# Attention and a mixture of experts on one core: token weights stored in two parts, and what runs between the two halves

## The chip, the cores and the metric

The kernel runs on one core of a Trainium2 chip. The metric is the device time of one execution in microseconds (us); lower is better. The kernel before takes 1068.06 us, the median of three runs (1067.65 to 1069.13).

## The reference, cut to what matters

A cross attention over 2048 tokens of 256 numbers (keys from 1601 context rows and the tokens themselves) is added to the tokens. Then every token is normalised, a router picks 2 of 8 experts for it, and the two experts' outputs, weighted, are added:

```python
    x = x + _L0_xattn_ref(ctx_768, _layernorm(x, axis=-1), ...)
    x = x + _L0_ffn_ref(_layernorm(x, axis=-1), router_w, w13, w2)
    # in _L0_ffn_ref:
    logits = jnp.einsum('bsh,eh->bse', x, router_w)
    probs = jax.nn.softmax(logits, axis=-1)
    weights, indices = jax.lax.top_k(probs, K)                       # K = 2
    weights = weights / (weights.sum(axis=-1, keepdims=True) + 1e-06)
    h13 = jnp.einsum('bsh,ehi->bsei', x, w13)
    gate, up = jnp.split(h13, 2, axis=-1)
    y = jnp.einsum('bsei,eih->bseh', _silu(gate) * up, w2)
    y_sel = jnp.take_along_axis(y, indices[..., None], axis=2)
    return (y_sel * weights[..., None]).sum(axis=2)
```

## The kernel before, in words

**Three stages.** A prologue makes keys, values and queries (to about 165 us). Attention follows in 16 units (4 heads by 4 blocks of 512 tokens), to about 800 us; in its pauses SP, ACT and GpSimd split the experts' weights into a high and a low part and store them to `wsp_d`. Then comes the routing (800 to 841 us), and last the experts (841 us to the end).

**The routing.** The 2048 tokens are 16 tiles of 128. The first 11 (`NA`, slice `A_`) have their two experts picked and their shares computed during the last attention unit (`ahead`, line 1090). The last 5 (`B_`) follow once attention is done. A token-expert pair gets a place in a list that is sorted by expert and cut into 39 blocks (`NBLK`) of 128 rows, each of one expert. VectorE (DVE) builds the list in a chain of small operations, lines 1164 to 1208: `top2`, the counts, `ranks`, then the marks `mov1` and `mov` (which block a pair lies in, lines 1180 to 1184), `shares(B_, 2)` (line 1185, eight operations from line 1058 on, which give the token weights `wd`), the marks `ohr` (which row of the block, `rows`, line 1082), then 32 small matmuls of TensorE (PE, line 1491) that turn marks into a table, and from it `gidx` (rows to gather, line 1196), `sidx` (rows to scatter to) and `eid` (experts of the blocks). The marks are bfloat16 but are made from float32 operands (`iot`, `rr`, `blk`, `til`).

**The gathered rows.** A row of `xln_d` in main memory holds a normalised token (256 numbers) and its 8 weights. ACT stores all weights in one transfer once both parts are ready (line 798): 2048 pieces of 32 bytes. GpSimd (POOL) waits for `gidx`, for `rows_out` (SP's word that all rows and the pad are stored) and for that store (lines 538 to 540), and then gathers block after block.

**The experts.** In step s POOL gathers block s and scatters block s-3, adding its rows to the output (lines 542 to 580). Before a scatter, a number of `sidx` is copied to `ring_s` (line 566). A scatter waits until the one before it has landed. PE, in `ffn` (line 1510), does for block s-1 the 12 matmuls of gate and up (lines 1501 to 1503), then transposes block s, then multiplies block s-2 by its second matrix. So block s must have been gathered before the output of block s-2 is made.

**The weights of the experts.** `load_w(e, half)` (line 376) brings 1.5 MB of expert e to SBUF, on SP's queue. Order: 0 and 1 in the last attention unit; 5 and 2 at its end; then, after `rows_out`, 4 and 3 (lines 420 to 424); SP then waits for the first two gathers (`g_in0`, `g_in1`, line 428) and loads 6 and 7. `w_in` tells PE how many experts are there.

The order on each engine is the program's; semaphores do the rest.

Of the kernel before, what the change touches and what calls it, by code (L numbers as in the profile page):

```python
# [6 lines left out]
BF16 = mybir.dt.bfloat16  # L7
# [6 lines left out]
P = 128  # L14
# [9 lines left out]
QB = 4  # L24
# [100 lines left out]
def build(nc, x, ctx_in, mask, ln_x_g, ln_x_b, ln_l_g, ln_l_b, qn_g, kn_g, w_lat, w_ctx, wo_t, bo,  # L125
# [7 lines left out]
    def sb(name, shape, dt=F32, at=stack):  # L133
        return at.enter_context(nc.sbuf_tensor(name, shape, dt))
# [4 lines left out]
    with stack:  # L139
# [59 lines left out]
        iot = sb("iot", [P, P], at=t2)  # L199
        til_i = sb("til_i", [P, 2 * NT], I32, at=t2)  # L200
        til = sb("til", [P, 2 * NT], at=t2)
# [26 lines left out]
        rr = sb("rr", [P, 2, NT], at=t2)  # L228
# [5 lines left out]
        blk = sb("blk", [P, 2 * NT], at=t2)  # L234
# [94 lines left out]
        def _(sp):  # L329
# [78 lines left out]
            sp.wait_ge(sem("ox"), 16 * NF)  # L408
            sp.wait_ge(sem("ol"), 16 * NF)
            sp.wait_ge(sem("ox_t"), 16 * QB)  # L410
            sp.wait_ge(sem("ol_t"), 16 * QB)
            sp.wait_ge(sem("pad_out"), 16)
            sp.sem_inc(sem("rows_out"), 1)


# [3 lines left out]

            load_w(4, 0)  # L420
# [4 lines left out]
            arrived(0)  # L425
            arrived(1)
            for k in range(2):
                sp.wait_ge(sem(f"g_in{k}"), 16)
            sp.wait_ge(sem("routed"), 1)
            for e in range(6, E):  # L430
                for half in range(2):
                    load_w(e, half)
# [5 lines left out]
        def _(pool):  # L438
# [60 lines left out]
            def constants():  # L499
# [12 lines left out]
                pool.tensor_copy(iot[:], iot_i[:]).then_inc(sem("iot"), 1)  # L512
                pool.tensor_copy(til[:], til_i[:]).then_inc(sem("consts"), 1)
# [23 lines left out]

            pool.wait_ge(sem("gidx"), 1)
            pool.wait_ge(sem("rows_out"), 1)
            pool.wait_ge(sem("wd_out"), 16)  # L540
# [18 lines left out]
            def scatter(s):  # L559
                if s.i is None and s.v == 0:  # L560
                    pool.wait_ge(sem("routed"), 1)
                pool.wait_ge(sem("ysb"), s.v + 1)
                if not (s.i is None and s.off < 2):
                    pool.wait_ge(sem(f"add{s.par}"), 16 * s.half)
                held()
                pool.tensor_copy(ring_s[:, s.par:s.par + 1], sidx[:, bass.ds(s.v, 1)]).then_inc(sem("rs"), 1)  # L566
                pool.wait_ge(sem("rs"), s.v + 1)
# [4 lines left out]
                pool.indirect_dma_start(out, bass.IndirectOffsetOnAxis(ap=ring_s[:, s.par:s.par + 1], axis=0),  # L572
# [15 lines left out]
        def _(act):  # L588
# [149 lines left out]

            def unit(w):
# [31 lines left out]
                if not w.last:  # L771
                    c_row(v, w.next_h % 2)

# [23 lines left out]
            act.wait_ge(sem("wd"), 2)  # L797
            act.dma_start(xln_d[:, DIM:DIM + E].rearrange("(t p) e -> p t e", p=P), wd[:]).then_inc(sem("wd_out"), 16)
# [26 lines left out]
        def _(dve):  # L825
# [256 lines left out]
            def rows(sl, k):  # L1082
                m = sl.stop - sl.start
                dve.tensor_tensor(ohr[:, k, sl, :], iot[:].unsqueeze(1).to_broadcast([P, m, P]),
                                  rr[:, k, sl].unsqueeze(2).to_broadcast([P, m, P]), ALU.is_equal)\
                    .then_inc(sem("ohr"), 1)
# [3 lines left out]
            def ahead(p):  # L1090

                if p == TOP_A_AT:
                    dve.wait_ge(sem("consts"), 6)
# [78 lines left out]
            link(dve.tensor_reduce(bst[:], below[:], AX, ALU.add))  # L1172
            ranks(B_, bR[:, 0, 0:NR * E], 2)
# [4 lines left out]
            link(dve.tensor_reduce(blk[:], pflat, AX, ALU.add))  # L1178
            link(dve.tensor_tensor(blk[:], blk[:], qb[:].rearrange("p k t -> p (k t)"), ALU.add))
            link(dve.tensor_tensor(mov1[:], iot[:, 0:NBLK].unsqueeze(1).to_broadcast([P, R, NBLK]),  # L1180
# [4 lines left out]
            shares(B_, 2)  # L1185
# [61 lines left out]
        def _(pe):  # L1247
# [236 lines left out]
            last.then_inc(sem("rk_mm"), 1)  # L1484
            pe.wait_ge(sem("mov"), 2)
# [9 lines left out]
            last.then_inc(sem("tab_mm"), 1)  # L1495

# [117 lines left out]
```

## Time and profile before

| | us |
|---|---|
| median of three runs | 1068.06 (1067.65 to 1069.13) |
| the profiled execution's own time | 1068.87 |
| its span, first to last instruction | 1066.1 |
| PE busy | 957.3 (90% of the span) |
| DVE busy | 711.4 (67%) |
| POOL busy | 567.5 (53%) |
| ACT busy | 484.2 (45%) |
| granted clock of PE, mean over the span | 0.962 |

Shares are of the whole span. The granted clock is told as a share of full speed: 1.00 is 2.4 GHz, 0.50 is 1.2 GHz. Of 40 equal slices of the span, PE is busy for less than half only in the first, and in the 31st and 32nd (800 to 853 us), where its granted clock is lower too.

### The profile page before, as it was taken

To read this page: it belongs to the slowest core of one execution; us is meant where nothing else is said; L and a number is where in the kernel's file an instruction comes from. 1 tells how busy PE (TensorE), PEld (TensorE's weight loads), DVE (VectorE), ACT (ScalarE), POOL (GpSimd) and SP (SyncE) were. 2 spreads that over 40 slices of the span, in tenths; PEclk is the share of its full clock that TensorE was granted. 3 is DMA by queue.
4 is the path that set the end of the run, shared out by engine and by line. 5 is a ranking of instruction groups with operands and counts; after the bars stand their busy time and mean duration, and the time that the engine had idled before them with its cause. 6 is when DMAs were issued, how large, how long until landed. Compare 5 with 4: busy or idle time off the path is not lost.

```text
span 1066.1 us, 15449 instructions
## 1 busy us (share of the span) xinstructions
PE 957.3 (90%) x4544; PEld 622.9 (58%) x4545; DVE 711.4 (67%) x1418; ACT 484.2 (45%) x752; POOL 567.5 (53%) x437
## 2 busy tenths in 40 slices
PE   2699869999999999999999999999994299999994
PEld 1565535556555556556556656556544278888883
DVE  3889886776786776786776776776787244444542
ACT  0456625545555455555555655655552022332321
POOL 5130016776677666676766676676600145556552
PEclk9899968999999999999999999999997599999998
DMA  6010021121122221221222122121439753333332
GB/s 184 20 46 15 0 94 55 53 72 60 60 69 66 70 69 61 73 70 65 69 71 65 65 80 65 60 85 55 160 134 367 275 193 55 50 55 50 51 54 25
DMA packets 70610, 87.49 MB, mean 82 GB/s; under 512 B 12603, under 2 KB 66812, under 8 KB 68508
## 3 DMA queue, kind: packets, MB, share of 16 engines
q1 hardware_dynamic: 52046, 70.73, 18.8%
q0 software_dynamic: 7488, 10.39, 6.1%
q10 hardware_dynamic: 11022, 5.71, 1.9%
q8 instruction: 27, 0.44, 0.2%
q14 instruction: 27, 0.22, 0.1%
HBM read 50.03 MB, written 36.77 MB: 81 GB/s over the span
## 4 chain that ended last, share of the span: by engine, by line
PE 70%; DVE 6%; issue 4%; DMA 3%; ACT 2%; ACTq 0%; POOL 0%; POOLq 0%; DVEq 0%
PE bPV L1400 20%; PE bM L1320 10%; PE bS L1389 9%; PE bS L1390 8%; DVE mpart L972 2%; PE bG L1501 2%; PE bH L1518 2%; PE bY L1501 2%; PE bG L1503 2%; PE bG L1502 2%; PE bY L1503 2%; PE bY L1502 2%; PE bU L1503 2%; PE bU L1501 2%; PE bU L1502 2%
## 5 line engine op out<-in xcount | busy, mean ns | idle before, releaser
L972 DVE TENSOR_REDUCE mpart<-bM 128x1 f32<-128x464 f32 x492 | 295.4, 634 | 126.3 <-PE bM L1320 124.8
L492 POOL TENSOR_TENSOR acc_p<-acc_p,PT 128x1024 f32<-128x1024 f32 x120 | 302.6, 2521 | 104.2 <-ACT PT L751 100.7
L751 ACT ACTIVATE PT<-bS 128x1024 f32<-128x1024 f32 (+1 forms) x240 | 237.5, 997 | 199.8 <-PE bS L1390 171.4
L1400 PE MATMUL bPV<-PT,V 128*64 128x512 f32 x928 | 230.6, 604 | 0.0
L1389 PE MATMUL bS<-QQ,S 128*128 128x512 f32 x464 | 189.8, 409 | 3.2 <-ACT PT L751 0.8
L1320 PE MATMUL bM<-S,QQ 128*128 128x464 f32 x492 | 174.4, 414 | 11.5 <-DVE mpart L972 6.3
L1390 PE MATMUL bS<-QQ,S 128*128 128x512 f32 x464 | 183.8, 396 | 0.0
L1320 PEld LDWEIGHTS bM<-S,QQ 128*128 128x128 f32 x492 | 84.9, 191 | 94.9 <-DVE mpart L972 70.2
L496 POOL TENSOR_TENSOR wraw<-wraw,whi 128x256 fp32r<-128x256 f32 x96 | 85.2, 888 | 69.3 <-ACT whi L712 69.3
L1389 PEld LDWEIGHTS bS<-QQ,S 128*128 128x128 f32 x464 | 87.9, 190 | 55.0 <-issue 26.0
L1400 PEld LDWEIGHTS bPV<-PT,V 128*64 128x64 f32 x928 | 58.7, 136 | 104.4 <-issue 92.9
L1390 PEld LDWEIGHTS bS<-QQ,S 128*128 128x128 f32 x464 | 87.9, 189 | 14.2
L1004 DVE TENSOR_TENSOR acc_d<-acc_d,PT 128x1024 f32<-128x1024 f32 (+1 forms) x58 | 89.4, 1542 | 0.8
L492 POOL TENSOR_TENSOR acc_p<-PT 128x1024 f32<-128x1024 f32 x15 | 38.4, 2557 | 86.0 <-ACT PT L751 86.0
L572 POOL DMA_INDIRECT out<-ysb,ring_s x39 | 62.3, 1598 | 39.0 <-POOL ring_s L566 33.0
L712 ACT CAST whi<-wraw 128x256 fp32r<-128x256 f32 x96 | 38.5, 402 | 81.3 <-DMA wraw<-w 78.1
L1221 DVE TENSOR_TENSOR hs<-hs,bU 128x512 f32<-128x512 f32 x39 | 26.8, 688 | 64.8 <-PE bU L1503 64.8
L806 ACT CAST hTe<-bH 128x512 fp32r<-128x512 f32 x39 | 22.9, 586 | 68.3 <-PE bH L1518 68.3
L555 POOL DMA_INDIRECT xg<-xln_d,gidx x5 | 5.1, 1020 | 84.5 <-issue 75.3
L555 POOL DMA_INDIRECT xg<-xln_d,ring_g x34 | 34.3, 1009 | 27.1 <-POOL ring_g L551 25.5
L1501 PE MATMUL bY<-W,hTe 128*128 x156 | 47.2, 303 | 1.5 <-DVE hTe L1215 1.5
L818 ACT CAST xTe<-bXe 128x256 fp32r<-128x256 f32 x39 | 14.6, 373 | 68.1 <-PE bXe L1539 68.1
(232 smaller groups left out, 1480.9 us busy)
## 6 DMA issues: line engine op xcount, KB each, us to landing
W<-wsp_d SPq DMA_DIRECT2D x16, 1536.0 KB, 10.5
wraw<-w SPq DMA_DIRECT2D x96, 128.0 KB, 2.4
wsp_d<-whi SPq DMA_DIRECT2D x96, 128.0 KB, 2.4
wsp_d<-wraw SPq DMA_DIRECT2D x96, 128.0 KB, 1.7
V<-x SPq DMA_DIRECT2D x1, 2048.0 KB, 13.1
xb_d<-xbs SPq DMA_DIRECT2D x16, 128.0 KB, 1.7
x<-xb_d ACTq DMA_DIRECT2D x12, 128.0 KB, 2.0
out<-x ACTq DMA_DIRECT2D x12, 128.0 KB, 1.8
```

The lines of the kernel that those rows point to most:

```text
L492: pool.tensor_tensor(acc_p[:], one, PT[:, q % NPT, :, :], ALU.add).then_inc(sem("z_p"), 1)
L496: pool.tensor_tensor(wraw[:, n % 2, :].bitcast(F32R), wraw[:, n % 2, :], whi[:, n % 2, :].bitcast(F32), ALU.subtract).then_inc(sem("wsplit ...
L751: act.activation(PT[:, p % NPT, 0:n, :], bS[(w.h + p) % 2][:, 0:n, :], ACT.Exp).then_inc(sem("exp"), 1)
L972: dve.tensor_reduce(mpart[:, i, g:g + 1], banks[k % len(banks)][:, 0:PIECE], AX, ALU.max)\
L1004: dve.tensor_tensor(acc_d[:, 0:m, :], one, PT[:, q % NPT, 0:m, :], ALU.add).then_inc(sem("z_d"), 1)
L1320: pe.matmul(banks[k % len(banks)][:, 0:PIECE], Q2[:, h % 2, i * P:(i + 1) * P], S2[:, h, g * PIECE:(g + 1) * PIECE], start=True, stop=True ...
L1389: pe.matmul(bS[sl][:, b, :], S1[:, h, c * P:(c + 1) * P], Q1[:, h % 2, :], start=True, stop=False)
L1390: last = pe.matmul(bS[sl][:, b, :], S2[:, h, c * P:(c + 1) * P], Q2[:, h % 2, :], start=False, stop=True)
L1400: last = pe.matmul(bPV[b * D:(b + 1) * D, 0, :], V[:, c, h * D:(h + 1) * D], PT[:, p % NPT, b, :], start=c < 2, stop=c >= NK - 2, skip_gro ...
L1501: pe.matmul(out_ap, st_hi, w[:, s, 0, lo:lo + n], start=first, stop=False)
L1502: pe.matmul(out_ap, st_lo, w[:, s, 0, lo:lo + n], start=False, stop=False)
L1503: return pe.matmul(out_ap, st_hi, w[:, s, 1, lo:lo + n], start=False, stop=last_)
```

## The change

- The weights of tiles 0 to 10 (`A_`) are stored by ACT at the end of the last attention unit, those of tiles 11 to 15 (`B_`) when ready (`wd_store`).
- The shares of `B_` move to POOL (`shares_b`); DVE keeps a sum (`den`) and a reciprocal of them.
- POOL waits, before the first gather, for the stored token rows (`ol`, `ol_t`) and both stores of weights; the waits for the rows of the output and its pad move to the first scatter. `rows_out` goes.
- SP waits for experts 0 and 1, and for the first two gathers, before it loads experts 4 and 3, and then 6 and 7.
- The marks' operands become bfloat16: `iotb`, `til`, `rr`, `blk`.
- Scatters with a fixed number (blocks 0, 1, 36, 37 and 38) read `sidx` without the copy to `ring_s`.
- PE gets 12 matmuls (128x128 by 512 columns) ahead of the table's, and 14 behind them, that write to banks that nobody reads.

```diff
+        iotb = sb("iotb", [P, P], BF16, at=t2)
         til_i = sb("til_i", [P, 2 * NT], I32, at=t2)
-        til = sb("til", [P, 2 * NT], at=t2)
+        til = sb("til", [P, 2 * NT], BF16, at=t2)
...
+        rr = sb("rr", [P, 2, NT], BF16, at=t2)
...
-        blk = sb("blk", [P, 2 * NT], at=t2)
+        ball = sb("ball", [P, 2 * NT], at=t2)
+        blk = sb("blk", [P, 2 * NT], BF16, at=t2)
...
             load_w(2, 0)
             load_w(2, 1)
...
-            sp.wait_ge(sem("ox"), 16 * NF)
-            sp.wait_ge(sem("ol"), 16 * NF)
-            sp.wait_ge(sem("ox_t"), 16 * QB)
-            sp.wait_ge(sem("ol_t"), 16 * QB)
-            sp.wait_ge(sem("pad_out"), 16)
-            sp.sem_inc(sem("rows_out"), 1)
...
+            arrived(0)
+            arrived(1)
+            for k in range(2):
+                sp.wait_ge(sem(f"g_in{k}"), 16)
+            sp.wait_ge(sem("ox_t"), 16 * QB)
             load_w(4, 0)
             load_w(4, 1)
             sp.wait_ge(sem("r_sh"), 4)
             load_w(3, 0)
             load_w(3, 1)
-            arrived(0)
-            arrived(1)
-            for k in range(2):
-                sp.wait_ge(sem(f"g_in{k}"), 16)
             sp.wait_ge(sem("routed"), 1)
+            sp.wait_ge(sem("pad_out"), 16)
             for e in range(6, E):
                 for half in range(2):
                     load_w(e, half)
...
+                pool.tensor_copy(iotb[:], iot_i[:]).then_inc(sem("consts"), 1)
                 pool.tensor_copy(til[:], til_i[:]).then_inc(sem("consts"), 1)
...
+            def shares_b():
+
+                sl, n = slice(NA, NT), NR
+                pool.wait_ge(sem("den"), 1)
+                pool.tensor_scalar(den[:, sl], den[:, sl], 1e-6, 1.0, ALU.mult, ALU.add).then_inc(sem("den"), 1)
+                pool.wait_ge(sem("den"), 2)
+                pool.tensor_tensor(den[:, sl], den[:, sl], ex[:, sl, E], ALU.add).then_inc(sem("den"), 1)
+                pool.wait_ge(sem("den"), 4)
+                pool.tensor_tensor(wgt[:, 1, sl], wgt[:, 0, sl], ex[:, sl, E], ALU.mult).then_inc(sem("p_wd"), 1)
+                pool.tensor_tensor(wd[:, sl, :], oh[:, 0, sl, :], wgt[:, 0, sl].unsqueeze(2).to_broadcast([P, n, E]),
+                                   ALU.mult).then_inc(sem("p_wd"), 1)
+                pool.wait_ge(sem("p_wd"), 2)
+                pool.tensor_tensor(rb[:, sl, :], oh[:, 1, sl, :], wgt[:, 1, sl].unsqueeze(2).to_broadcast([P, n, E]),
+                                   ALU.mult).then_inc(sem("p_wd"), 1)
+                pool.wait_ge(sem("p_wd"), 3)
+                pool.tensor_tensor(wd[:, sl, :], wd[:, sl, :], rb[:, sl, :], ALU.add).then_inc(sem("wd"), 1)
+
+            shares_b()
+            pool.wait_ge(sem("ol"), 16 * (NT - QB))
+            pool.wait_ge(sem("ol_t"), 16 * QB)
+            pool.wait_ge(sem("wd_out"), 32)
             pool.wait_ge(sem("gidx"), 1)
-            pool.wait_ge(sem("rows_out"), 1)
-            pool.wait_ge(sem("wd_out"), 16)
...
             def scatter(s):
...
                     pool.wait_ge(sem("routed"), 1)
+                    pool.wait_ge(sem("ox"), 16 * (NT - QB))
+                    pool.wait_ge(sem("ox_t"), 16 * QB)
+                    pool.wait_ge(sem("pad_out"), 16)
...
-                held()
-                pool.tensor_copy(ring_s[:, s.par:s.par + 1], sidx[:, bass.ds(s.v, 1)]).then_inc(sem("rs"), 1)
-                pool.wait_ge(sem("rs"), s.v + 1)
+                if s.i is None:
+                    rows = sidx[:, s.v:s.v + 1]
+                else:
+                    held()
+                    pool.tensor_copy(ring_s[:, s.par:s.par + 1], sidx[:, bass.ds(s.v, 1)]).then_inc(sem("rs"), 1)
+                    pool.wait_ge(sem("rs"), s.v + 4 - RING_FROM)
+                    rows = ring_s[:, s.par:s.par + 1]
...
                 held()
-                pool.indirect_dma_start(out, bass.IndirectOffsetOnAxis(ap=ring_s[:, s.par:s.par + 1], axis=0),
+                pool.indirect_dma_start(out, bass.IndirectOffsetOnAxis(ap=rows, axis=0),
...
+            def wd_store(lo, hi, n):
+
+                act.wait_ge(sem("wd"), n)
+                act.dma_start(xln_d[lo * P:hi * P, DIM:DIM + E].rearrange("(t p) e -> p t e", p=P), wd[:, lo:hi, :])\
+                    .then_inc(sem("wd_out"), 16)
...
                 if not w.last:
                     c_row(v, w.next_h % 2)
+                else:
+                    wd_store(0, NA, 1)
...
-            act.wait_ge(sem("wd"), 2)
-            act.dma_start(xln_d[:, DIM:DIM + E].rearrange("(t p) e -> p t e", p=P), wd[:]).then_inc(sem("wd_out"), 16)
+            wd_store(NA, NT, 2)
...
-                dve.tensor_tensor(ohr[:, k, sl, :], iot[:].unsqueeze(1).to_broadcast([P, m, P]),
+                dve.tensor_tensor(ohr[:, k, sl, :], iotb[:].unsqueeze(1).to_broadcast([P, m, P]),
...
-                    dve.wait_ge(sem("consts"), 6)
+                    dve.wait_ge(sem("consts"), 7)
...
             link(dve.tensor_reduce(bst[:], below[:], AX, ALU.add))
+            dve.wait_ge(sem("r_ex"), 2)
+            dve.tensor_reduce(den[:, B_], ex[:, B_, 0:E], AX, ALU.add).then_inc(sem("den"), 1)
             ranks(B_, bR[:, 0, 0:NR * E], 2)
...
-            link(dve.tensor_reduce(blk[:], pflat, AX, ALU.add))
-            link(dve.tensor_tensor(blk[:], blk[:], qb[:].rearrange("p k t -> p (k t)"), ALU.add))
-            link(dve.tensor_tensor(mov1[:], iot[:, 0:NBLK].unsqueeze(1).to_broadcast([P, R, NBLK]),
+            link(dve.tensor_reduce(ball[:], pflat, AX, ALU.add))
+            link(dve.tensor_tensor(blk[:], ball[:], qb[:].rearrange("p k t -> p (k t)"), ALU.add))
+            dve.wait_ge(sem("den"), 3)
+            dve.reciprocal(wgt[:, 0, B_], den[:, B_]).then_inc(sem("den"), 1)
+            link(dve.tensor_tensor(mov1[:], iotb[:, 0:NBLK].unsqueeze(1).to_broadcast([P, R, NBLK]),
                                    blk[:].unsqueeze(2).to_broadcast([P, R, NBLK]), ALU.is_equal))
             dve.tensor_tensor(mov[:, :, 0, :], mov1[:], til[:].unsqueeze(2).to_broadcast([P, R, NBLK]), ALU.mult)\
                 .then_inc(sem("mov"), 1)
             dve.tensor_scalar(mov[:, :, 1, :], mov1[:], row[:, 0:1], None, ALU.mult).then_inc(sem("mov"), 1)
-            shares(B_, 2)
             rows(B_, 0)
             rows(B_, 1)
...
             last.then_inc(sem("rk_mm"), 1)
+
+            def extra(n, b):
+
+                for _ in range(n):
+                    pe.matmul(b[:, 0, :], W[:, SLOT, 0, 0:P], W[:, SLOT, 0, 0:512], start=True, stop=True)
+
+            pe.wait_ge(sem("w_in"), 1)
+            extra(12, bFX[0])
             pe.wait_ge(sem("mov"), 2)
...
             last.then_inc(sem("tab_mm"), 1)
+            extra(14, bFX[1])
```

## Rows read from the trace of the kernel before

**Rows 1.** Chain that ended last, 820 to 846 us: start, duration, what.

```profile
826.19 14.18 DMA xln_d<-wd
...
841.38 3.02 DMA xg<-xln_d,gidx
```

**Rows 2.** Busy time by stretch: PE, PEld, DVE, ACT, POOL, then PEclk, DMA share, GB/s.

```profile
826.00:846.00 20.00, 1.71 (x15) 0.95 (x13) 5.18 (x18) 0.81 (x2) 2.20 (x2) 0.50 0.68 258
...
850.00:852.00 2.00, 2.00 (x7) 1.27 (x5) 0.12 (x1) 0.00 (x0) 0.00 (x0) 0.59 1.03 435
```

**Rows 3.** Timeline 798 to 845 us: start, duration, engine, line, operation [idle before].

```profile
821.12 1.46 DVE L1180 TENSOR_TENSOR mov<-iot,blk 128x1248 bf16<-128x1248 f32 x1
...
822.61 1.46 DVE L1182 TENSOR_TENSOR mov<-mov,til 128x1248 bf16<-128x1248 bf16 x1
...
823.99 0.54 DVE L1184 TENSOR_SCALAR mov<-mov,row 128x1248 bf16<-128x1248 bf16 x1
...
824.44 0.18 DVE L1058 TENSOR_REDUCE den<-ex 128x5 f32<-128x40 f32 x1
...
826.07 1.55 DVE L1084 TENSOR_TENSOR ohr<-iot,rr 128x640 bf16<-128x640 f32 x2
...
824.58 1.61 PE L1491 MATMUL bR<-mov,ohr 128*128 128x78 bf16 x22 [7.24 <-DVE mov L1184]
...
829.15 0.18 DVE L1196 TENSOR_SCALAR gidx<-tok 128x39 int32<-128x39 f32 x1
```

**Rows 4.** Chain that ended last, 841 to 885 us.

```profile
846.32 0.79 PE bG L1501
...
847.11 0.43 PE bG L1502
...
859.68 6.57 DMA out<-ysb,ring_s
```

**Rows 5.** Timeline of POOL in the experts: scatters 1, 3 and 35.

```profile
867.06 1.59 POOL L572 DMA_INDIRECT out<-ysb,ring_s  x1 [2.18 <-DMA out<-ysb,ring_s]
...
877.78 1.59 POOL L572 DMA_INDIRECT out<-ysb,ring_s  x1 [2.02 <-DMA out<-ysb,ring_s]
...
1041.09 1.60 POOL L572 DMA_INDIRECT out<-ysb,ring_s  x1 [0.91 <-POOL ring_s L566]
```

**Rows 6.** Timeline 759 to 776 us, a small operation of POOL.

```profile
766.06 0.28 POOL L519 TENSOR_SCALAR thr<-iot 128x16 f32<-128x16 f32 x1
```

**Rows 7.** Line L496, whole span: nanoseconds of one, least, median, most.

```profile
L496 POOL TENSOR_TENSOR wraw<-wraw,whi x96: 719/734/1729, 140.4 to 760.8; 128x256 fp32r<-128x256 f32 x96
```

**Rows 8.** Line L402, whole span: landing of its stores of 128 rows.

```profile
DMA to landing us min/median/max: 1.9/2.3/3.0
```

**Rows 9.** Line L378, the two loads of expert 2, and their landing.

```profile
L378 SPq DMA_DIRECT2D W<-wsp_d x2: 453/456/458, 813.4 to 813.9; - x2
...
DMA to landing us min/median/max: 7.2/8.8/10.4
```

**Rows 10.** Timeline 759 to 776 us, DVE after the picks.

```profile
774.59 1.23 DVE L1004 TENSOR_TENSOR acc_d<-PT 128x1024 f32<-128x1024 f32 x1 [3.63 <-PE bT L1336]
```

**Rows 11.** Chain that ended last, 1040 to 1066 us.

```profile
1047.21 0.23 PE bU L1502
...
1049.14 0.50 DVE ysb L1240
...
1050.83 3.84 DMA out<-ysb,ring_s
...
1055.45 1.57 POOL out L572
```

**Rows 12.** Line L378, the four loads of experts 6 and 7, and their landing.

```profile
L378 SPq DMA_DIRECT2D W<-wsp_d x4: 319/425/807, 845.8 to 847.1; - x4
...
DMA to landing us min/median/max: 7.1/12.7/18.6
```

**Rows 13.** Line L555, the gather of block 3, issued at 854 us: its landing.

```profile
DMA to landing us min/median/max: 7.9/7.9/7.9
```

More of the change, by code:

```diff
@@ L227, in build @@
         qb = sb("qb", [P, 2, NT], at=t2)
-        rr = sb("rr", [P, 2, NT], at=t2)
+        rr = sb("rr", [P, 2, NT], BF16, at=t2)
         cmp8 = sb("cmp8", [P, E, NT], at=t2)
```

## The prediction

> **What bounds the kernel now.** I read the chain that ended last first. Between attention and experts it has one long piece that is no engine's: the store of the token weights takes 14.18 us to land, from 826.19 to 840.37, and 1.0 later POOL starts the first gather, at 841.38, which lands after 3.02 [rows 1]. Next the busy time by stretch: from 826 to 846 PE works for 1.71 of 20 us, and its granted clock is 0.50, the 1.2 GHz level [rows 2]. Then the timeline of the routing, for what the gathers could have waited for otherwise: `gidx` is written at 829.15 and 0.18 later done, so 11.0 us of the store's landing stand alone on the path [rows 3]. Last POOL in the experts' stage: scatter 0 at 859.68, scatter 1 at 867.06, scatter 3 at 877.78, scatter 35 at 1041.09; the last 32 steps take 5.10 each [rows 4, 5]. Nothing in the change touches that pace. So the stage to judge is 820 to 880 us, and the sum is: when does the first gather start, and how much of that is still there when the steps have reached 5.10.
>
> **First gather, the indices.** Eight DVE operations, from 824.44 to the marks at 826.07, leave this chain: 1.63. A reduction (0.18), a reciprocal of about that size and two gaps come back ahead of `mov1`: 0.41 [rows 3]. So `gidx` is done 1.22 earlier, at 828.1.
>
> The bfloat16 operands touch `mov1` and its product (1.46 each) and two `ohr` (1.55 together): 4.47 us on the path [rows 3]. Bounds: no gain, the price that they have now; and the ratio of the product with `row`, bfloat16 to bfloat16 in 0.54 where the others need 1.46 for as many elements, which would take 2.8 off. That one reads a single tensor; the others read two, one of them repeated for each element, and are nearer to themselves. I take no gain. The other way, DVE could be held up by the four POOL operations that now run beside it, 0.28 each [rows 6]: 1.1. So `gidx` at 828.1, between 825.3 and 829.2.
>
> The Trainium skill speaks against this part: in "Vector Engine (DVE) Microarchitecture Reference", section 5.1 Performance modes, an operation with two sources of 2 bytes, one of which reads one element again and again, ran at the single rate. By it `gidx` stays at 828.1; at the double rate that the same section gives where all steps are one, it would be at about 825.9. No row here has such an operation with all operands in bfloat16.
>
> **First gather, the weights.** On the new path the reciprocal ends where `mov1` starts, at 821.12 and 0.41 later, 821.5 [rows 3]; four POOL operations follow. At 0.28 each they end at 822.6 [rows 6]. POOL's split of an expert's weights takes 0.73, but 1.73 at worst [rows 7]; with that 1.0 added to each of the four it is 826.6. I take the middle, 824.6, as DVE works all the time but in short operations too.
>
> A rule of the Trainium skill bears on this ("SBUF — State Buffer", on the two sides of the memory): a GpSimd operation that reads SBUF and a VectorE operation with two inputs there exclude each other for a whole instruction. By it the late end, 826.6, is the right one, and the first gather is 1.7 later than I say below; that is one of the rivals.
>
> The store then has 640 pieces of the 2048. Low: 1.9, a store of 128 larger rows [rows 8]. High: the old store's rate, 14.18 x 640 / 2048 = 4.4. Expert 2's weights have landed by 813.9 + 10.4 = 824.3 [rows 9], and SP now issues no more until two gathers are in, so the DMA is quiet; I take the middle, 3.2. Weights stored: 827.8, between 824.5 and 831.0. The first gather starts 1.0 after the later of the two, at 829.1 (826.3 to 832.0), against 841.38: **12.3 us earlier** (9.4 to 15.1).
>
> **What costs nothing.** The store of the first 11 tiles, 1408 pieces, by the same rate 9.7 us, is issued as attention ends and has over 15 us until the second store. One more cast in POOL's constants delays the picks of the last attention unit; DVE sits idle for 3.63 after them [rows 10]. The 12 matmuls ahead of the table take 12 x 0.43 = 5.2 at the low clock, within the 7.24 for which PE waits for `mov` [rows 3, 4]. The waits taken from the gathers were met long before `gidx`. The loads of experts 4 and 3 come later, but their blocks are some 12 steps of 5.10 off.
>
> **The clock.** Block 0's 12 matmuls of gate and up start at 846.32 and are 0.43 apart; at full clock 0.23 [rows 4, 11]. The clock was 0.50 until late in 850 to 852 us, where its mean is 0.59 [rows 2], after some 5 us of matmuls without a pause. With 12 and 14 matmuls ahead of it, block 0 may start at 2.4 GHz: 12 x 0.20 = 2.4 gained. The 14 start about 0.7 ahead of `gidx`, at 827.4, and take 3.2 or 6.0, to 830.6 or 833.4; the first gather lands at 829.1 + 3.02 = 832.1. So at the low clock they hold block 0 up by 1.3. I take 2.4 less 0.5 for a late rise: **1.9** (-1.3 to 2.4).
>
> **The copies to `ring_s`.** In the tail, the block's output is ready at 1049.14 + 0.50, and its scatter starts at 1050.83, 1.19 later, with the copy. From a landing at 1050.83 + 3.84 to the next scatter, 1055.45, where the copy is done, it is 0.78 [rows 11]. So 0.4 goes for block 37 and as much for block 0; the last block's copy is hidden by that landing. **0.8.**
>
> **What is given back.** SP issued four loads from 845.8 to 847.1, 4.4 after the first gather's start; the last landed at 847.1 + 18.6 = 865.7, and from the first landing at 852.9 on it was 4.3 for each [rows 12]. Now eight come there: from 829.1 + 4.4 = 833.5, for 19.9 + 4 x 4.3 = 37 us, until about 870. Queued behind SP's wait are only those loads; POOL's gathers and scatters share the DMA engines with them. Scatter 0, in that load, took 6.57 to land [rows 4], against 3.84 [rows 11], and scatter 1 had to wait for it: a step of 7.38 in place of 5.10 [rows 5]. Before, scatters met the load for 6.0 us (859.68 to 865.7). Now scatter 0 is at 859.68 - 12.3 - 1.9 - 0.4 = 845.1, and they meet it for 25. Of 19 us more, 1 - 5.10 / 7.38 = 31% is lost: **-6.0**. Bounds: nothing, if the steps stay at 5.10; and 9.8, if a scatter is slowed as much as the one gather in full load, 7.9 against 3.02 [rows 1, 13]: 8.7 to land, a step of 9.5, 46% of 25 us, less the 1.9 of before.
>
> **Sum.** 12.3 + 1.9 + 0.8 - 6.0 = 9.0 us. The profiled execution (1068.87, span 1066.1) would come to 1059.9; it is 0.8 above the median of 1068.06, which becomes 1059.1.
>
> **Rivals.** *POOL's operations end late* (0.10): each of the four is stretched by the 1.0 of the worst row, as DVE works beside it without a pause. The weights are stored at 829.8 and the first gather starts at 830.8: 7.3, 1060.8. Against it, POOL's median operation shows no such stretch [rows 7]. The rule quoted above is this case. *The load hides* (0.18): PE works 5.1 of each 5.10, a scatter has slack of a step, and the steps hold their pace; for it speaks that between scatters 1 and 3 the old kernel made up part of its delay, against it the 2.18 that POOL waits at scatter 1 [rows 5]. Nothing is given back: 15.0, 1053.1. *The clock stays low* (0.13): the two pauses around the table are still there, and PE falls back to 1.2 GHz; block 0 gains nothing and waits for the 14: 5.8, 1062.3. *Full load on each scatter* (0.12): the bound of 9.8: 5.2, 1062.9. *Slower* (0.06): the chain of scatters, each waiting for the landing before it, in eight loads. Scatter 3 was at 877.78 and now is three steps behind 845.1; at 10.9 a step nothing is left. For 12.5 a scatter would need 11.7 to land: scatter 3 at 882.6, 4.8 later than before, less 0.4 at the end: 1072.5. The only scatter that was seen in the load took 6.57, which speaks against it; it was in the load for 6.0 of that. *No change* (0.05): the same chain at about 10.9 a step, or weights that land no earlier because POOL and DVE hold each other up and the first gather waits on. Then 1068.
>
> **How the numbers follow.** My forecast has 0.36. Twice the uncertainty of the runs, 0.2% or 2.1 us, is about what a measurement can tell from no change. Faster than that are the forecast and the first four rivals, 0.89; within it 0.05; slower 0.06. The range reaches from the case in which the load hides, 1053.0, to the low clock and the full load together, 12.3 - 1.3 + 0.8 - 9.8 = 2.0, 1066.0.
>
> **What would show it.** In the new profile: the first gather at 829, behind a second store of some 3 us; `mov1` still at 1.46; block 0's matmuls 0.23 apart; eight loads that last until about 870; steps between scatters of 7 us until then and 5.10 after. Wrong would be: a first gather later than 832, scatters at 5.10 from the start, matmuls at 0.43, or steps beyond 9.

## The result, and the profile after

The kernel after takes 1065.54 us, the median of 20 executions (1063.71 to 1068.37), against 1068.15 for the kernel before beside it: a ratio of 0.9979, 95% interval 0.9972 to 0.9985, so 1.6 to 3.0 us faster. The forecast was 9.0 us faster. The profiled execution took 1064.43 us with a span of 1062.7; the one of before had 1068.87 and 1066.1.

The change does what it was forecast to do as far as the first scatter. The chain that ended last (start, duration, what):

```profile
829.24 3.11 DMA xg<-xln_d,gidx
...
834.51 0.23 PE bG L1544
...
845.04 10.28 DMA out<-ysb,sidx
...
858.73 9.70 DMA xg<-xln_d,ring_g
```

Set against [rows 1] and [rows 4]: the first gather starts 12.14 earlier, scatter 0 starts 14.64 earlier (859.68 to 845.04), and block 0's matmuls are 0.23 apart in place of 0.43. But scatter 0, which landed in 6.57, now needs 10.28, and a gather beside it 9.70.

The timeline of the routing shows what sets the first gather now:

```profile
817.03 4.49 PE L1522 MATMUL bFX<-W 128*128 128x512 f32 x12
...
821.19 1.42 DVE L1214 TENSOR_TENSOR mov<-iotb,blk 128x1248 bf16<-128x1248 bf16 x1
821.35 1.32 POOL L543 TENSOR_TENSOR wgt<-wgt,ex 128x5 f32<-128x5 f32 x1 [2.38 <-DVE wgt L1213]
822.63 0.25 POOL L544 TENSOR_TENSOR wd<-oh,wgt 128x40 f32<-128x40 f32 x1
822.64 1.56 DVE L1216 TENSOR_TENSOR mov<-mov,til 128x1248 bf16<-128x1248 bf16 x1
822.96 1.35 POOL L547 TENSOR_TENSOR rb<-oh,wgt 128x40 f32<-128x40 f32 x1
...
824.39 0.39 POOL L550 TENSOR_TENSOR wd<-wd,rb 128x40 f32<-128x40 f32 x1
824.57 1.62 DVE L1114 TENSOR_TENSOR ohr<-iotb,rr 128x640 bf16<-128x640 bf16 x2
...
826.88 5.15 PE L1522 MATMUL bFX<-W 128*128 128x512 f32 x14
827.72 0.18 DVE L1229 TENSOR_SCALAR gidx<-tok 128x39 int32<-128x39 f32 x1
```

The second store of the weights (line L765, from 820 us on: its issue and its landing):

```profile
L765 ACTq DMA_DIRECT2D xln_d<-wd x1: 373/373/373, 824.8 to 824.8; - x1
...
DMA to landing us min/median/max: 1.9/1.9/1.9
```

It is in at 826.7, ahead of `gidx` at 827.9. So the first gather now waits for the indices, the other end of [rows 3], and no longer for the store.

Then the lead goes. The timeline of POOL, its scatters (start, duration, what, idle before and what ended it):

```profile
845.04 1.64 POOL L595 DMA_INDIRECT out<-ysb,sidx  x1 [4.89 <-issue]
856.14 1.60 POOL L595 DMA_INDIRECT out<-ysb,sidx  x1 [8.16 <-DMA out<-ysb,sidx]
867.54 1.60 POOL L595 DMA_INDIRECT out<-ysb,ring_s  x1 [6.65 <-DMA out<-ysb,sidx]
873.84 1.60 POOL L595 DMA_INDIRECT out<-ysb,ring_s  x1 [0.91 <-POOL ring_s L588]
...
1037.22 1.60 POOL L595 DMA_INDIRECT out<-ysb,ring_s  x1 [0.92 <-POOL ring_s L588]
1041.94 1.56 POOL L595 DMA_INDIRECT out<-ysb,sidx  x1 [3.12 <-DMA out<-ysb,ring_s]
1047.55 1.54 POOL L595 DMA_INDIRECT out<-ysb,sidx  x1 [4.05 <-DMA out<-ysb,sidx]
```

Against [rows 4] and [rows 5], the lead is 14.64 at scatter 0, 10.92 at scatter 1, 3.94 at scatter 3, and still 3.87 at scatter 35. POOL stands 8.16 and 6.65 us ahead of scatters 1 and 2, waiting for the scatter before to land. So 10.7 of 14.6 us are given back within three steps of 11.1, 11.4 and 6.3. In those steps lie the eight loads of experts 4, 3, 6 and 7 (line L380: issue, landing) and full DMA engines (windows: PE, PEld, DVE, ACT, POOL, then PEclk, DMA share, GB/s):

```profile
L380 SPq DMA_DIRECT2D W<-wsp_d x8: 319/488/867, 833.6 to 837.5; - x8
...
DMA to landing us min/median/max: 7.1/21.4/34.5
```

```profile
820.00:822.00 2.00, 1.52 (x6) 0.86 (x5) 1.90 (x5) 0.00 (x0) 0.65 (x1) 0.94 0.96 412
...
845.00:868.00 23.00, 13.85 (x69) 11.26 (x67) 6.17 (x14) 3.71 (x7) 6.08 (x7) 0.93 1.01 398
...
864.00:868.00 4.00, 0.00 (x0) 0.00 (x0) 0.54 (x1) 0.00 (x0) 0.46 (x1) 1.00 0.98 398
868.00:872.00 4.00, 3.53 (x19) 3.37 (x19) 0.66 (x4) 0.37 (x1) 2.35 (x3) 0.57 0.48 119
```

The last load lands by 837.5 + 34.5 = 872.0, and until then PE is idle for whole windows (864 to 868; the row of 820 to 822 is for the clock, below); behind that pause its granted clock falls to 0.57 for a while.

### The profile page after: what moved, and what is told of

It is laid out like the page before. It is cut to its first block, busy times and chain, and to the rows that moved or that the text cites. A ratio compares the mean times of both kernels' runs of the same rounds, so it can differ in the third digit from the quotient of the medians.

```text
span 1062.7 us, 15497 instructions
## 1 busy us (share of the span) xinstructions
PE 965.9 (91%) x4570; PEld 629.9 (59%) x4571; DVE 710.6 (67%) x1412; ACT 484.5 (46%) x752; POOL 570.1 (54%) x439
## 4 chain that ended last, share of the span: by engine, by line
PE 70%; DVE 7%; issue 4%; DMA 3%; ACT 2%; ACTq 0%; POOL 0%; POOLq 0%; DVEq 0%
PE bPV L1433 20%; PE bM L1353 10%; PE bS L1422 9%; PE bS L1423 8%; DVE mpart L1002 2%; DMA out<-ysb,sidx 2%; PE bG L1543 2%; PE bY L1543 2%; PE bY L1544 2%; PE bY L1545 2%; PE bH L1560 2%; PE bT L1368 2%; ACT PT L780 2%; PE bG L1545 1%; PE bG L1544 1%
## 5 line engine op out<-in xcount | busy, mean ns | idle before, releaser
L595 POOL DMA_INDIRECT out<-ysb,ring_s x34 | 54.3, 1597 | 37.0 <-POOL ring_s L588 30.4
L1543 PE MATMUL bY<-W,hTe 128*128 x156 | 48.2, 309 | 1.5 <-DVE hTe L1248 1.5
L1544 PE MATMUL bY<-W,hTe 128*128 x156 | 45.0, 288 | 0.0
L1545 PE MATMUL bY<-W,hTe 128*128 x156 | 44.9, 288 | 0.0
```

Source lines behind the costliest of these rows:

```text
L1543: pe.matmul(out_ap, st_hi, w[:, s, 0, lo:lo + n], start=first, stop=False)
L1544: pe.matmul(out_ap, st_lo, w[:, s, 0, lo:lo + n], start=False, stop=False)
L1545: return pe.matmul(out_ap, st_hi, w[:, s, 1, lo:lo + n], start=False, stop=last_)
```

## The experiments

All edits but the last are to the kernel after. The late loads are those of experts 4, 3, 6 and 7; a quiet scatter lands in 3.84 [rows 11] and a quiet step takes 5.10 [rows 5]. Each ratio is to the kernel before, with its 95% interval. My theory was that the late loads hold up the scatters by their long rows; the rivals are in the expectations.

### Shorter rows

```diff
-                for c in range(0, EW, WPC):
+                n = 512 if e in (3, 4, 6, 7) else WPC
+                for c in range(0, EW, n):
...
```

`WPC` is `EW`, a row of 12 KB; 512 columns make rows of 2 KB, 1536 rows of 6 KB.

> Changed kernel, but the loads of experts 4, 3, 6 and 7 are cut into six transfers each, with rows of 2 KB in place of 12 KB; the bytes are the same. Theory (pieces): a scatter in the load takes 10.3 us to land, against 3.8, because each of its pieces waits for a long piece of the weights on the shared DMA engines. Then scatters 0 and 1 land in 4 to 6.5, the steps between scatters are 5 to 7 in place of 11, and the time is 1056 to 1061. Rival (bytes): the engines are full until about 868 us whatever the pieces are; scatters 0 and 1 still land in 9 to 11 and the time is 1064 to 1067.

> The loads of the weights of experts 4, 3, 6 and 7 in pieces with rows of 6 KB (12 KB in the kernel after, 2 KB in the run before this one). Theory (a scatter's packets wait behind whole rows of the load, so the landing grows with the row): the scatters in the load land in 8 to 9.5 us, between the 10.3 of 12 KB and the 6.9 of 2 KB, steps 9 to 10.5 us, time 1063 to 1065. Rival (what helped with 2 KB was that SP issues 48 transfers slowly, not the row): as with 2 KB only when the issue becomes the limit; with two transfers in place of one it does not, so steps stay at 11 us and the time at 1065 to 1066.5.

Measured with 2 KB: 1061.67, ratio 0.9945 (0.9931 to 0.9958); scatters in the load land in some 6.9, steps 7.6 to 7.8. Its scatters in 846 to 870 us:

```profile
DMA to landing us min/median/max: 3.9/6.9/7.0
```

The engines were no less full (share 1.07, 383 GB/s), so the length of the row counts. But the time lies just above the theory's range and the landings above its 6.5. With 6 KB: landings of 7.6 to 8.8, steps near 9.5, as the theory has it; its time, 1061.49, ratio 0.9942 (0.9928 to 0.9955), is below what it expected and equal to that with 2 KB. The two traces are further apart than the two medians: the profiled executions took 1059.58 with 2 KB and 1064.45 with 6 KB. The landings order the rows; the medians of these two do not.

### What the loads collide with

```diff
             arrived(1)
-            for k in range(2):
-                sp.wait_ge(sem(f"g_in{k}"), 16)
             sp.wait_ge(sem("ox_t"), 16 * QB)
+            sp.wait_ge(sem("ol_t"), 16 * QB)
+            sp.wait_ge(sem("pad_out"), 16)
             load_w(4, 0)
...
             load_w(3, 1)
+            for k in range(2):
+                sp.wait_ge(sem(f"g_in{k}"), 16)
```

The loads of 4 and 3 are back behind expert 2, once with 12 KB rows and once with 2 KB rows for the late loads.

> Changed kernel, but experts 4 and 3 are loaded right behind expert 2, as before the change, and only 6 and 7 after the first two gathers. Theory (the load that was moved behind the gathers is what gives the gain back): the second store of weights and the first two gathers meet the load and the first block comes 5 to 8 later, at 839 to 842, but the load ends at about 860 in place of 868, and only scatter 0 meets it: the time is 1061 to 1065. Rival (a quiet start is worth more than the load costs later): 1066 to 1070.

> Rows of 2 KB for the loads of experts 4, 3, 6 and 7, and the loads of 4 and 3 back in their old place, behind expert 2 and ahead of the gathers. Theory (rows set what a small transfer pays in the load): the second store of the token weights lands in 6 to 10 us in place of some 15, the first gather starts at 832 to 836, and the time is 1060 to 1064: the order is worth less once the rows are short. Rival (the quiet start is worth the same whatever the rows): first gather at 838 or later, time 1064 to 1067.

With 12 KB rows the time is 1066.76, ratio 0.9996 (0.9988 to 1.0005): the rival holds, without the moved loads nothing is won. The chain that ended last of that kernel shows why:

```profile
824.81 13.34 DMA xln_d<-wd
...
839.47 3.03 DMA xg<-xln_d,gidx
```

The second store, a third of the old one, still takes 13.34 with the load around it, against 1.9 without. So it was not its 2048 pieces that made the old store slow [rows 1]; most of it was the load. With 2 KB rows in the old place it lands in 8.3, the first gather starts at 834.25, and the time is 1063.06, ratio 0.9956 (0.9941 to 0.9970), as the theory has it.

```diff
             sp.wait_ge(sem("ox_t"), 16 * QB)
+            sp.wait_ge(sem("ysb"), 6)
             load_w(4, 0)
```

> The kernel after, with SP waiting for the result of block 5 (six of the 39 blocks done) before it issues the loads of experts 4, 3, 6 and 7. Theory (the load itself makes the scatters slow, wherever it lies): scatters 0 to 4 land in 3.8 to 5 us with steps of 4.6 to 5.8, and about three scatters behind them land in 9 to 11 us; the cost has moved and the time stays at 1064 to 1067. Rival (the first scatters are slow by themselves, from the low clock of TensorE, from rows of the output that are still written, or from the first use of the addresses): scatters 0 to 2 still land in 8 us or more, and with the later ones slowed as well the time is 1068 to 1076; or, if they are quick and the later ones are too, 1054 to 1060.

This run moves the load without changing it. 1071.20, ratio 1.0029 (1.0015 to 1.0043): slower than before. POOL's timeline, scatters 4 to 8:

```profile
866.23 1.60 POOL L596 DMA_INDIRECT out<-ysb,ring_s  x1 [0.93 <-POOL ring_s L589]
871.86 1.60 POOL L596 DMA_INDIRECT out<-ysb,ring_s  x1 [0.92 <-POOL ring_s L589]
882.95 1.60 POOL L596 DMA_INDIRECT out<-ysb,ring_s  x1 [7.10 <-DMA out<-ysb,ring_s]
893.92 1.60 POOL L596 DMA_INDIRECT out<-ysb,ring_s  x1 [4.37 <-DMA out<-ysb,ring_s]
904.25 1.60 POOL L596 DMA_INDIRECT out<-ysb,ring_s  x1 [6.49 <-DMA out<-ysb,ring_s]
```

Scatters 0 to 4 now go at 4.7 to 5.6 a step, and the three from 871.86 on need steps of 10.3 to 11.1: the slowness goes with the load and not with the first blocks. The time is above the theory's 1067 and in the range of the rival, but scatters 0 to 2 land in 3.7 to 3.8, not in the 8 or more that the rival wants. The load costs some 6 us more than in the kernel after, which fits that there the first 11 us of the load (834 to 845) lie ahead of any scatter.

### The small parts of the change

```diff
-            pe.wait_ge(sem("w_in"), 1)
-            extra(12, bFX[0])
...
-            extra(14, bFX[1])
```

```diff
-        til = sb("til", [P, 2 * NT], BF16, at=t2)
+        til = sb("til", [P, 2 * NT], at=t2)
```

The second edit is made to `rr`, `blk` and `iotb` alike.

> Changed kernel without the 26 matmuls that nobody reads. Theory: block 0's matmuls are 0.43 apart again and it is done 2.4 later, but the load ends when it did, and the steps of 11 run up to its end either way, so less than that reaches the end: 0 to 1.5 slower, 1065.5 to 1067. Rival (all of it reaches the end): 2.4 to 2.7 slower, 1068.

> Changed kernel with the marks' operands in float32 again. Theory: the operations ran at the single rate in bfloat16 as well, so the three kinds of marks take 1.4 to 1.6 as before, the indices are ready at the same time within 0.3, and the time is that of the changed kernel within 0.5. Rival: bfloat16 saves something in POOL's or the matmuls' share and the indices are 0.5 to 2 later.

Without the 26 matmuls scatter 0 starts at 846.66, 1.6 later than with them (the first gathers are 0.1 apart), but the time, 1065.67, ratio 0.9985 (0.9977 to 0.9994), can't be told from that of the kernel after. With float32 marks it is 1065.89, ratio 0.9987 (0.9978 to 0.9995), and the operations that read them take as long. In its timeline:

```profile
821.26 1.42 DVE L1214 TENSOR_TENSOR mov<-iotb,blk 128x1248 bf16<-128x1248 f32 x1
...
824.65 1.62 DVE L1114 TENSOR_TENSOR ohr<-iotb,rr 128x640 bf16<-128x640 f32 x2
```

### How much of the load is under way at a time

With rows of 2 KB, SP issues a piece only when the piece before the last has landed:

```diff
+                        k = half * EW // n + c // n + LATE.index(e) * 2 * EW // n
+                        done = sem(f"late{k % 2}")
+                        if k >= 2:
+                            sp.wait_ge(done, 16 * (k // 2))
...
+                        .then_inc(done, 16)
```

> Rows of 2 KB as in the earlier run, and SP issues a piece only when the piece before the last has landed, so that two are under way at a time. Theory (what a scatter pays is the row of the load in front of each of its packets and its share of the bandwidth): with fewer bytes queued the load takes longer, to 880 to 900, the scatters land in 4.5 to 6 us, and the sum over them is as with 2 KB rows or a little better: 1059 to 1062.5. Rival (the load's queue depth matters, not only its rows): steps of 5 to 5.5 us from scatter 1 on and 1054 to 1058. The other way, expert 3's weights come late (needed at about block 13, near 905 us) and PE waits: over 1063.

1078.94, ratio 1.0107 (1.0091 to 1.0122): far off, by a wait that my edit made. The waits of PE:

```profile
PE bG L1557 <- SPq L426: 20.9, 1, 20.9
```

Line L426 is SP's word that an expert's weights are in. For expert 2, loaded long before, it stood on SP's queue behind all 48 pieces, which now take until 912 us. The scatters meanwhile landed in 4.3 to 5.5. In the next kernels that word is given between the pieces (`arrived(2)`, then a load, then `arrived(3)`, and so on):

> As the run with two pieces of 2 KB rows in flight, where PE stood 20.9 us for a signal that SP had queued behind all 48 pieces; here SP gives each expert's signal between the pieces. Theory (that stand was the whole loss): it is gone, the scatters in the load keep their 4.8 us and steps of 5.3 to 6 us until about 912, and with 12 to 13 blocks at 0.7 us over the quiet step the cost of the load is 8 to 10 us against some 10 with 2 KB rows issued at once: 1058 to 1062.5. Rival (a load that leaves the engines idle a quarter of the time is paid back by nothing: less per scatter, more scatters): the same 1061 to 1063 as with 2 KB rows at once, or more. The other way, PE waits for expert 3's weights: over 1064.

> Four pieces of 2 KB rows in flight in place of two, with the signals between them. Theory (the landing of a scatter goes with what of the load is queued on the engines at its start): landings of 5.5 to 6.5 us, between the 4.8 with two and the 6.9 with all issued at once, the load ends between 875 and 895, time 1057 to 1062. Rival (the engines are as full with four as with all): landings near 6.9 us, the load over at about 872, time 1060.5 to 1063.

> Two pieces of 6 KB rows in flight (768 KB each), signals between. Theory (row and queue both count): with two big pieces in flight the engines stay nearly full, landings 7.5 to 9 us as with 6 KB rows at once (8.8), the load ends at 872 to 885, time 1061 to 1064. Rival (only the queue counts, not the row): landings of 5 to 6 us and 1057 to 1061.

> The rows of 12 KB of the kernel after, with one transfer of 1.5 MB in flight at a time, signals between. Theory (the row sets it): a scatter that meets the transfer still lands in 9 to 10.5 us, some fall in the gap between two transfers and land in 4 to 7; the load ends at 878 to 890; time 1063 to 1067. Rival (what is queued behind sets it): landings of 5 to 7 us and 1059 to 1062.

> One piece of 2 KB rows in flight (two before), the signal of each expert given as soon as its weights are in. Theory (what a scatter pays is what of the load is in flight when it starts, and a scatter under some 4.3 us costs nothing, since the quiet step of 5.07 us is then set by PE): landings of 3.9 to 4.5 us, steps of 5.1 to 5.4 us, the load spread until 965 to 980, and 1052 to 1057. Rival (what is left of the cost with two in flight is the bytes, whoever sends them when): as with two, 1058 to 1061. The other way, weights come late for expert 3 (needed about 912) or 6: PE waits on SP's signal, over 1060.

> Two pieces in flight with rows of 1 KB (128 KB a piece, 96 pieces). Theory (both the row and what is in flight count): landings of 4.0 to 4.6 us, close to one piece of 2 KB, as the bytes in flight are the same; the load spread until 930 to 980; 1052 to 1058. Rival (only the number of transfers in flight counts): landings of 4.7 us as with two pieces of 2 KB, steps of 5.7 us for twice as long, 1058 to 1064.

The results together. Landing and DMA share are read while the load lasted (the scatters' line, the windows); "lost" is the time from scatter 0 to the first one that the load no longer slows (it lands in 3.6 to 4.0), less 5.10 a step. The times are medians, the other columns are of one profiled execution each:

| row, under way at a time | landing: least, median, most | DMA share | lost, us | time, us | ratio |
|---|---|---|---|---|---|
| 12 KB, all (kernel after) | 5.2, 10.3, 10.6 | 1.01 | 13.5 | 1065.54 | 0.9979 (0.9972 to 0.9985) |
| 6 KB, all | 7.6, 8.7, 8.8 | 1.02 | 12.4 | 1061.49 | 0.9942 (0.9928 to 0.9955) |
| 2 KB, all | 3.9, 6.9, 7.0 | 1.07 | 7.9 | 1061.67 | 0.9945 (0.9931 to 0.9958) |
| 6 KB, two | 3.8, 6.7, 7.8 | 0.94 | 12.9 | 1064.62 | 0.9980 (0.9968 to 0.9992) |
| 2 KB, four | 4.6, 6.2, 7.1 | 0.94 | 10.4 | 1062.04 | 0.9950 (0.9934 to 0.9965) |
| 12 KB, one | 3.8, 5.8, 7.2 | 0.81 | 11.3 | 1061.90 | 0.9951 (0.9936 to 0.9965) |
| 2 KB, two | 4.1, 4.7, 5.2 | 0.78 | 7.1 | 1058.46 | 0.9919 (0.9905 to 0.9933) |
| 2 KB, one | 3.7, 4.2, 5.0 | 0.59 | 4.5 | 1057.12 | 0.9906 (0.9891 to 0.9920) |
| 1 KB, two | 3.7, 4.1, 4.5 | 0.66 | 2.9 | 1054.21 | 0.9874 (0.9860 to 0.9888) |

The run with 12 KB rows one at a time was to tell row from queue, and it speaks for the queue: 5.8 to land where my theory wanted 9 to 10.5. Its scatters in 844 to 892 us:

```profile
DMA to landing us min/median/max: 3.8/5.8/7.2
```

Two of 6 KB gave landings between theory and rival, 6.7, and a time above both. Four of 2 KB land in 6.2, as the theory has it, but 1062.04 is just above its range and within the rival's. These two settle nothing: their scatters gain, but the load lasts longer and more scatters meet it, so that two of 6 KB lose as much as all at once. Two of 2 KB hold the theory, at the low end of its range. The last two rows show that what was left there was still the load under way and not its bytes, which are the same in each row of the table: with 1 KB rows, two at a time, the engines are busy for 0.66 of the time, PE waits for no gather, and 21 steps under the load lose 2.9 us. One of 2 KB, at 1057.12, lies just above the 1052 to 1057 that the theory gave. For 1 KB rows, two at a time, the scatters' line, and the window over the load:

```profile
DMA to landing us min/median/max: 3.7/4.1/4.5
```

```profile
845.00:955.00 110.00, 106.69 (x636) 90.92 (x635) 51.58 (x127) 32.71 (x64) 62.35 (x81) 1.00 0.66 153
```

From 845 to 868 us the kernel after has PE busy for 13.85 us of 23; here, with 1 KB rows, it is 106.69 of 110. The last piece is issued at 955.7, and PE waits for no expert's weights. By these rows a scatter that lands in up to 4.2 should cost nothing, since 0.9 behind the landing the next one starts (1037.22 + 3.79 to 1041.94) and PE's step is 5.10. The profiles of the last two kernels of the table agree (spans of 1054.1 and 1054.2); why their medians are 2.9 apart they don't show.

### Is the move itself the gain?

The loads of 4 and 3 begun ahead of the gathers again, two pieces at a time, of 2 KB rows and then of 1 KB rows (where expert 3's part still waits for the first two gathers):

> Two pieces of 2 KB rows in flight, but with the loads of experts 4 and 3 begun in their old place, behind expert 2 and ahead of the first gathers. Theory (the quiet start is worth what the load does to the second store of the token weights, and a paced load does little to it): the second store lands in 3 to 6 us, the first gather starts at 830 to 834 and the time is 1058 to 1062: the move that the change makes is worth 0 to 3 us once the load is paced. Rival (the store of many small pieces suffers from any load): it lands in 8 us or more, first gather at 836 or later, 1063 to 1067.

> Two pieces of 1 KB rows in flight, with the loads of experts 4 and 3 begun in their old place ahead of the first gathers; the signals of experts 0 and 1 go ahead of them (in the earlier run of this kind they stood behind pieces, PE's extra matmuls waited for them, and the index table came 7 us late, which spoiled it). Theory (the quiet start is a matter of the full queue): the second store lands in 2.5 to 4 us, the first gather starts at 829 to 832, 1053 to 1058 as with the loads behind the gathers. Rival (the small store and the gathers suffer from any load): the store lands in 6 us or more, first gather at 833 or later, 1058 to 1063.

The first of these was spoiled: 1066.35, ratio 0.9986 (0.9974 to 0.9998). Its store landed in 3.1, but I had left SP's word on expert 0 behind pieces, and PE stood 10.8 us for it ahead of the 12 extra matmuls, with the table's matmuls queued behind them; `gidx` came at 834.9. With that word ahead and 1 KB rows, the store lands in 2.5, the first gather starts at 829.81, and the time is 1054.52, ratio 0.9867 (0.9850 to 0.9885): the same as with the loads behind the gathers. So where the load begins matters here only while it fills the engines.

Then the kernel before, with nothing of the change, and its late loads in pieces of 1 KB rows, two at a time, each word to PE as soon as the weights are in:

```diff
+                n = 256 if e in LATE else WPC
...
+                        if k >= 2:
+                            sp.wait_ge(done, 16 * (k // 2))
```

> The kernel before, with nothing of the change, but its loads of experts 4, 3, 6 and 7 in pieces of 1 KB rows, two in flight, in their old places, each signal as soon as its weights are in. Theory (most of what the change can win is the full queue in front of the one store of the token weights): that store, issued at 826.2 and landed in 14.2 us in the kernel before, lands in 4 to 6 us here, the first gather comes at about 831 to 833 in place of 841.4, scatters in the load take 4.0 to 4.6 us, and the time is 1056 to 1061: as much as the change wins, or more. Rival (the 2048 small rows of that store are slow by themselves): it still lands in 11 us or more and the time is 1062 to 1067.

1058.61, ratio 0.9908 (0.9890 to 0.9925). The chain that ended last, against [rows 1]:

```profile
826.19 3.86 DMA xln_d<-wd
...
831.08 3.46 DMA xg<-xln_d,gidx
```

The old store of 2048 pieces lands in 3.86 in place of 14.18, and the first gather starts 10.3 earlier; 9.7 of that is left in the span (1066.1 to 1056.4). The pacing alone wins 8 to 12 us, more than the whole change (1.6 to 3.0). On top of it the change, but for the place of expert 4's load, is worth 4.1 by the medians (1058.61 to 1054.52), and as much by the traces. Scatter 0 without and with it:

```profile
849.41 1.64 POOL L588 DMA_INDIRECT out<-ysb,ring_s  x1 [0.90 <-POOL ring_s L582]
...
845.30 1.64 POOL L613 DMA_INDIRECT out<-ysb,sidx  x1 [4.52 <-issue]
```

Of the 4.11, 1.27 is the earlier first gather and 2.84 the shorter way from there to the scatter. The timelines split the 2.84: 2.05 lies in block 0's gate and up (from the first of these matmuls to `hs`: 836.46 to 841.63 without the change, 834.64 to 837.76 with it), which is the clock, 0.23 between `ysb` and the scatter, which is the copy, and the rest ahead of block 0's matmuls.

## Why the prediction was right and wrong

**First gather, the indices and the weights**: right, with some luck in the last digits. The indices were forecast for 828.1 and come at 827.9, the weights for 827.8 and 826.7, the gather for 829.1 and 829.24; it starts 1.34 behind the indices, not 1.0. In the traces of the variants that are the same code up to there, the first gather starts between 828.98 and 831.63. The bfloat16 marks gave nothing, as taken; the rule of the Trainium skill ("Vector Engine (DVE) Microarchitecture Reference", section 5.1 Performance modes) agrees with 1.42 for either type. The store took 1.9, the low bound, not 3.2. POOL's four operations end at 824.8 against 824.6 forecast, but not by an even stretch: two of them take 1.32 and 1.35, each to 0.1 behind the end of the DVE operation beside it, and the others 0.25 and 0.39. The Trainium skill's "SBUF — State Buffer", on the two sides of the memory, says that a GpSimd operation that reads SBUF and a VectorE operation with two inputs there exclude each other; the trace agrees, and the end that I had tied to it, 826.6, was too late because only two of the four met one.

**The clock**: right. The clock is 0.94 in 820 to 822 us, and block 0's matmuls run at 0.23 from their second on; from the first of them to `hs` it takes 3.11 in place of 5.56, so 2.45 against the 1.9 forecast. Scatter 0 was forecast for 845.1 and is at 845.04. The clock is not certain, though: in the profiled execution with 2 KB rows, all issued at once, it was 0.63 and 0.51 in 834 to 838 us. The last of the 26 matmuls had ended 1.65 before block 0 came; block 0's ran 0.43 apart from the third on, and scatter 0 came 17.1 behind the first gather in place of 15.8. In the twelve other traces with these matmuls and a first gather before 832 it stayed at 1.00 there.

**The copies to `ring_s`**: 0.23 in place of 0.8. Ahead of scatter 0 it was 0.23 and not 0.4: 1.02 from the end of `ysb` (844.02) to the scatter, against 1.25 before (858.43 to 859.68). The 0.4 at the end was not there: scatter 37 waits for the landing of scatter 36 (4.73 us) and not for its own row numbers, and the end keeps 3.4 of a lead of 3.87.

**What is given back**: this step failed, in its size. The place was right (the chain of scatters, load until about 870, found at 872), the price was not: I took 6.57 for a landing and 7.38 for a step, from the one scatter that the kernel before had in its load, and got 6.0; measured are landings of 10.3 and 10.6, steps of 11.1 and 11.4 (beyond the 9 that I had named as a sign of being wrong), and 10.7 given back. Even my outer bound, 8.7 to land and 9.8 given back, was too low. That scatter met the last 6.0 us of four loads, a queue that was running dry. The table shows that what counts is how much of a load with how long a row is under way; a row from the end of a queue bounds the price from below. At the end another 0.5 goes, so 14.6 - 10.7 - 0.5 = 3.4 is the change of the span. The mechanism is that of the rival "Slower", short of its price, since the third scatter met only the end of the load.

## What to carry to other kernels

Here a large transfer that was needed late, issued all at once, slowed each small transfer that the path waited for while it drained, and moving it only moved the cost to other small transfers. Issue it in short rows, few at a time, each behind the landing of an earlier one, and look at what else stands on the issuing queue: a word to another engine queued behind the pieces cost 20.9 us here. When a wait for a store is the bound, ask first what shares the DMA engines with it; here pacing the load was worth more than rebuilding the store.

## What the runs showed of the hardware that was not expected

- A store of 2048 rows of 32 bytes lands in 14.18 beside 12 KB rows that fill the engines and in 3.86 beside 1 KB rows, two transfers at a time. The count of its rows, by which I scaled it, matters far less: the store of 640 takes 13.34 beside the former and 2.5 beside the latter. The first store of the kernel after, 1408 rows as attention ends, took 15.0 where the scaling gave 9.7; nothing waited for it.
- A scatter of 128 rows lands in 3.84 alone and in 10.3 beside the same load, with the engines moving 398 GB/s. The Trainium skill ("DMA: Bandwidth & Descriptors", section Queues, rings and completion order) has each engine take turns between its queues a packet at a time. Landings that fall with the row, from 10.3 over 8.7 to 6.9 at equally full engines, agree; that one transfer of 12 KB rows at a time gives 5.8 shows that the row is not all of it, and no row here shows the turns themselves.
- A POOL operation on 128x5 numbers took 1.32, as it started 0.16 behind a DVE operation with two inputs; one on 128x40 that started between two of them took 0.25.
